# Second cross-attention of a decoder: value products in pairs of steps, preparation in another order, four score banks

**Profile.** The page is one execution under the profiler, slowest core; times in us unless marked ns, Lnnn a source line. Parts: engine busy times, 40 slices in busy tenths (PEclk is TensorE's granted clock), DMA queues, the critical chain, the costliest instruction groups (busy, mean ns, idle before and its releaser), DMA issues. The chain is left out here.

```text
span 2688.9 us, 43379 instructions
## 1 busy us (share of the span) xinstructions
PE 2544.2 (95%) x13772; PEld 1805.1 (67%) x13772; DVE 1683.0 (63%) x3282; ACT 1346.2 (50%) x2306; POOL 953.8 (35%) x569
## 2 busy tenths in 40 slices
PE   8889999999999999999999979769999999999898
PEld 8767777777777777777777768544454544544676
DVE  5756665666666556666566568876767767674422
ACT  0345544554455445554454456414566565656554
POOL 1035555545554555455555612121121211211111
PEclk6699999999999999999999979868999999999899
DMA  3020000000000000000000000023232322311000
GB/s 97 1 92 23 1 23 23 22 0 23 22 23 0 22 23 22 5 18 22 23 11 0 1 0 1 0 82 102 69 89 55 78 65 68 88 44 34 1 4 9
DMA packets 24810, 86.39 MB, mean 32 GB/s; under 512 B 8233, under 2 KB 10726, under 8 KB 24070
## 3 DMA queue, kind: packets, MB, share of 16 engines
q1 hardware_dynamic: 24250, 84.98, 12.2%
q10 hardware_dynamic: 432, 0.07, 0.0%
HBM read 48.61 MB, written 0.82 MB: 18 GB/s over the span
## 5 line engine op out<-in xcount | busy, mean ns | idle before, releaser
L975 POOL TENSOR_TENSOR acc<-acc,p 120x800 f32<-120x800 f32 (+1 forms) x320 | 607.4, 1898 | 535.9 <-ACT p L913 527.7
L826 PE MATMUL pvb<-p,ctxN 120*128 120x400 f32 (+1 forms) x1536 | 582.2, 501 | 4.2 <-DVE oraw L1065 3.1
L1052 DVE TENSOR_TENSOR p<-ring,krs 120x800 f32<-120x800 f32 (+1 forms) x384 | 378.4, 987 | 267.2 <-PE ring L816 240.3
L892 ACT ACTIVATE sq<-knb 120x512 f32<-120x512 f32 (+1 forms) x368 | 219.9, 597 | 549.1 <-PE knb L748 333.9
L2146 ACT ACTIVATE c_p<-c_ring 120x400 f32<-120x400 f32 (+1 forms) x768 | 344.6, 501 | 270.9 <-PE c_ring L2068 270.9
L913 ACT ACTIVATE p<-p,bias 120x800 f32<-120x800 f32 (+1 forms) x384 | 366.9, 957 | 152.9 <-DVE p L1052 151.6
L826 PEld LDWEIGHTS pvb<-p,ctxN 120*128 120x128 f32 (+1 forms) x1536 | 289.0, 189 | 149.6 <-ACT p L913 4.8
L2258 DVE TENSOR_REDUCE c_mx<-c_aux 128x1 f32<-128x480 f32 (+3 forms) x624 | 358.2, 646 | 3.8 <-PE c_aux L2050 0.9
L814 PE MATMUL ring<-qp_high,ctx_high 128*120 128x400 f32 (+1 forms) x768 | 336.7, 438 | 8.1 <-DVE p L1052 8.1
L2068 PE MATMUL c_ring<-c_qstack,c_kstack 97*120 97x400 f32 (+1 forms) x768 | 251.0, 408 | 24.2 <-ACT c_p L2146 16.8
L816 PE MATMUL ring<-qp_high,ctx_low 128*120 128x400 f32 (+1 forms) x768 | 264.8, 345 | 0.0
(11 more groups left out here) (288 smaller groups left out, 3939.1 us busy)
## 6 DMA issues: line engine op xcount, KB each, us to landing
c_kstack<-c_khigh SPq DMA_DIRECT2D x128, 180.5 KB, 3.8
ctx_in<-in_ctxT SPq DMA_DIRECT2D x16, 722.0 KB, 4.2
c_ctxT<-in_ctxT SPq DMA_DIRECT2D x16, 722.0 KB, 4.1
c_kstack<-c_klow SPq DMA_DIRECT2D x64, 180.5 KB, 3.7
ctxN<-in_ctxN SPq DMA_DIRECT2D x16, 720.0 KB
w_up<-in_w_up SPq DMA_DIRECT2D x2, 2048.0 KB
w_down<-in_w_down SPq DMA_DIRECT2D x1, 2048.0 KB
w_down<-in_w_down SPq DMA_DIRECT2D x1, 1024.0 KB
```

Source lines behind the costliest of these rows:

```text
L826: t = pe.matmul(pvb[:, a, 0:4 * L], ctxN[u][0:rows(c), c, :], p[s % 4][0:rows(c), a * 4 * L:(a + 1) * 4 * L], start=(c == 0), stop=(c == C ...
L975: pool.tensor_tensor(acc[half][0:r, :], acc[half][0:r, :], p[s % 4][0:r, :], ALU.add).then_inc(s_acc, 1)
L1052: dve.tensor_tensor(p[s % 4][0:r, :].rearrange("p (a h l) -> p a h l", a=2, h=4), ring[0:r, 2 * (i % 2):2 * (i % 2) + 2, 0:4 * L].rearrang ...
```

**Old kernel.**

| what | value |
|---|---|
| median of 3 runs | 2694.13 us (2689.01 to 2697.79) |
| the profiled execution: time, span of the core | 2690.65 us, 2688.9 us |
| granted TensorE clock, mean over the span | 0.952 |
| TensorE, VectorE, ScalarE, GpSimd busy in the span | 95%, 63%, 50%, 35% |
| score matmuls of the stage (c_ring, 97x400) | 768, mean 408 ns |
| value matmul records of the stage (c_pvb, 120x200) | 3072, mean 345 ns |
| maxima: matmuls (c_aux, bf16), reductions on VectorE | 624, mean 387 ns; 624, mean 646 ns |
| exponentials of the stage (c_p) | 768, mean 501 ns |

**Computes.**

```python
# B, TQ, TK = 16, 100, 1444; H = 16, DH = 8 (second layer's xattn)
...
x = _layernorm(x + _L1_xattn_ref(x, ctx_1024, L1_xattn_Wq, L1_xattn_bq, L1_xattn_Wk, L1_xattn_bk,
                                 L1_xattn_Wv, L1_xattn_bv, L1_xattn_Wo, L1_xattn_bo), axis=-1)
# per head: softmax((x Wq + bq)(ctx Wk + bk)^T / sqrt(8)) (ctx Wv + bv), heads joined, then Wo and bo
...
```

**Patch.** Two value groups of `weigh` run one behind the other in every odd step (for the steps three and two back), and none in even steps. Both halves of the value sums lie in one PSUM bank instead of two, and the score ring has four banks instead of three; a score matmul waits for the exponential four banks back. The plan is written by names: queries in step 0, keys in steps 1, 3 and 8, values in steps 1, 2 and 5, tail units in steps 2, 4 and 6, the maxima in steps 3 to 20 and by thirds of the context, their turn in step 21. A step that begins with a keys unit does it before its scores on TensorE, and ScalarE empties the keys before that step's exponentials. The bf16 copy of the keys is made by thirds.

```diff
+    RING = 4
+    SUMS = [slice(256 * half, 256 * half + 2 * L) for half in range(2)]
...
-        ring = n.ps("c1_ring", SLOTS)
-        pvb = n.ps("c1_pvb", 2)
+        ring = n.ps("c1_ring", RING)
+        pvb = n.ps("c1_pvb", 1)
...
-        plan = {0: [0], 1: [1], 2: [2, 3], 3: [4, 5], 4: [6, TURN_SUMS], 5: [LAST_V, TURN_CAT], 6: [OUT], 21: [TURN]}
-        FIRST, AFTER = 6, 20
-        for i in range(3 * TILES):
-            plan.setdefault(FIRST + i * (AFTER - FIRST) // (3 * TILES), []).append(MAXIMA + i)
+        plan = {0: ["queries four", "queries"], 1: ["keys 0", "values 0"], 2: ["values 1", "sums"],
+                3: ["keys 1"], 4: ["turn cat"], 5: ["values 2"], 6: ["out"], 8: ["keys 2"], 21: ["turn maxima"]}
+        MAXIMA_BY = [0, 0, 0, 1, 3, 4, 6, 9, 10, 12, 15, 17, 20, 22, 24, 27, 29, 32, 34, 37, 39]
+        for i in range(3 * TILES):
+            step = [at for at, by in enumerate(MAXIMA_BY) if by <= i][-1] + 1
+            plan.setdefault(step, []).append(f"maximum {i}")
...
-                if not (isinstance(b, int) and b == 0 and s == 0):
-                    pe.wait_ge(s_exp, 2 * (NS * b + s) - 1)
                 for a in range(2):
                     g, i = 2 * half + a, 2 * s + a
-                    t = pe.matmul(ring[0:r, i % SLOTS, 0:4 * L], kstack[u][0:STACK + 1, g, off(c):off(c) + r],
+                    if not (isinstance(b, int) and b == 0 and s < 2):
+                        pe.wait_ge(s_exp, 2 * (NS * b + s) + a + 1 - RING)
+                    t = pe.matmul(ring[0:r, i % RING, 0:4 * L], kstack[u][0:STACK + 1, g, off(c):off(c) + r],
...
-                if c == 0 and not (isinstance(b, int) and b == 0):
-                    pe.wait_ge(s_take, 2 * b + half - 1)
+                if c == 0 and not (isinstance(b, int) and b == 0 and half == 0):
+                    pe.wait_ge(s_take, 2 * b + half)
...
-                    t = pe.matmul(pvb[32 * q:32 * q + 32, half, 0:2 * L],
+                    t = pe.matmul(pvb[32 * q:32 * q + 32, 0, SUMS[half]],
...
-                    first = max(0, len(units) - 2)
+                    first = max(1 if units and units[0] in KEYS else 0, len(units) - 2)
                     for i in units[:first]:
                         do(b, 1 - u, i)
                     score(b, u, s)
                     for i in units[first:first + 1]:
                         do(b, 1 - u, i)
-                    if s >= LAG:
-                        weigh(b, u, s - LAG)
-                    elif tail:
-                        weigh(b - 1, 1 - u, NS - LAG + s)
+                    for back in range(LAG + 1, LAG - 1, -1) if s % 2 else ():
+                        if s >= back:
+                            weigh(b, u, s - back)
+                        elif tail:
+                            weigh(b - 1, 1 - u, NS + s - back)
...
+                    for third in range(3):
+                        if prep and place[f"keys {third}"] in plan.get(s, []):
+                            keep_high(b, third)
...
-                    if prep and s < 3:
-                        keep_high(b, s)
                     if prep and s == 2:
                         keep_high_queries(b)
-                        narrow(b)
+                    for third in range(3):
+                        if prep and place[f"keys {third}"] in plan.get(s - 1, []):
+                            narrow(b, third)
```

More of the change, by code:

```diff
@@ L1921, in cross_attention_1 @@
         s_half = n.sem("c1_s_half")
[L1925 to L1928, removed]
+        plan = {0: ["queries four", "queries"], 1: ["keys 0", "values 0"], 2: ["values 1", "sums"],
[4 more added lines that the diff above has]
+            plan.setdefault(step, []).append(f"maximum {i}")
+        names = [name for s in range(NS) for name in plan.get(s, [])]
+        place = {name: i for i, name in enumerate(names)}
+        plan = {s: [place[name] for name in plan[s]] for s in plan}
+        UNITS = len(names)
+        QALL, QT, TURN = place["queries four"], place["queries"], place["turn maxima"]
+        KEYS = {place[f"keys {j}"]: j for j in range(3)}
+        VALUES = {place[f"values {j}"]: j for j in range(3)}
+        MAXIMA = {place[f"maximum {j}"]: j for j in range(3 * TILES)}
+        LAST_KEYS, LAST_MAXIMUM = place["keys 2"], place[f"maximum {3 * TILES - 1}"]
+        TURN_SUMS, TURN_CAT, OUT = place["sums"], place["turn cat"], place["out"]
         TAIL = [TURN_SUMS, TURN_CAT, OUT]
@@ L1940, in counts @@
                 return 1
-            return {TURN_SUMS - 1: 2, LAST_V: 3}.get(i, 1)
-        plan = {0: [0], 1: [1], 2: [2, 3], 3: [4, 5], 4: [6, TURN_SUMS], 5: [LAST_V, TURN_CAT], 6: [OUT], 21: [TURN]}
-        FIRST, AFTER = 6, 20
-        for i in range(3 * TILES):
-            plan.setdefault(FIRST + i * (AFTER - FIRST) // (3 * TILES), []).append(MAXIMA + i)
+            return 2 if i + 1 in TAIL else 1
         first_plan = [i for i in range(UNITS) if i not in TAIL]
@@ L1974, in stack_keys @@
             def stack_keys(b, u):
-                sp.wait_ge(s_ufree, unit(b - 1, QALL))
+                sp.wait_ge(s_ufree, unit(b - 1, LAST_KEYS) + 1)
                 for g in range(4):
@@ L1996, in _ @@
                     b = 2 * i + u
-                    sp.wait_ge(s_unit, unit(b - 1, LAST_V) + 1)
+                    sp.wait_ge(s_unit, unit(b - 1, LAST_KEYS) + 1)
                     load(b + 2, u)
@@ L2015, in do @@
                 bank = i % SLOTS
-                if i < 3:
-                    lo, hi = THIRDS[i]
+                if i in KEYS:
+                    lo, hi = THIRDS[KEYS[i]]
                     t = pe.matmul(aux[:, bank, 0:hi - lo], k["wk2"][:, :], ctxT[u][:, lo:hi], start=True, stop=True)
@@ L2042, in do @@
                     t = pe.matmul(aux[0:L, bank, 0:D], catT[:, :], k["wo2T"][:, :], start=True, stop=True)
-                elif i < TURN:
-                    t_, part = (i - MAXIMA) // 3, (i - MAXIMA) % 3
+                elif i in MAXIMA:
+                    part, t_ = MAXIMA[i] // TILES, MAXIMA[i] % TILES
                     lo, hi = THIRDS[part]
-                    if i == MAXIMA:
-                        pe.wait_ge(s_k16, b + 2)
+                    if t_ == 0:
+                        pe.wait_ge(s_k16, 3 * (b + 1) + part + 1)
+                    if MAXIMA[i] == 0:
                         pe.wait_ge(s_q16, b + 2)
@@ L2116, in _, with keep_high @@
         def _(act):
-            def keep_high(b, i):
-                if i == 0 and not (isinstance(b, int) and b == -1):
+            def keep_high(b, third):
+                if third == 0 and not (isinstance(b, int) and b == -1):
                     act.wait_ge(s_stack, 12 * 16 * (b + 1))
-                    act.wait_ge(s_k16, b + 1)
-                lo, hi = THIRDS[i]
+                    act.wait_ge(s_k16, 3 * (b + 1))
+                lo, hi = THIRDS[third]
+                i = place[f"keys {third}"]
                 act.wait_ge(s_unit, unit(b, i) + 1)
@@ L2131, in keep_high_queries, with narrow @@
                 act.activation(qparts[:, :, :], qall[:, :, :], ACT.Copy).then_inc(s_qhigh, 1)
[L2133 to L2137, removed]
+            def narrow(b, third):
+                if not (isinstance(b, int) and b == -1):
+                    act.wait_ge(s_ufree, unit(b, 0))
+                act.wait_ge(s_high, 3 * (b + 1) + third + 1)
+                lo, hi = THIRDS[third]
+                act.activation(k16[:, lo:hi], khigh[:, lo:hi].bitcast(F32), ACT.Copy).then_inc(s_k16, 1)
             def batch(b, u, nth, prep=True, tail=True):
@@ L2145, in batch @@
                     for a in range(2):
-                        act.activation(p[s % 4][0:r, a * 4 * L:(a + 1) * 4 * L], ring[0:r, (2 * s + a) % SLOTS, 0:4 * L],
+                        act.activation(p[s % 4][0:r, a * 4 * L:(a + 1) * 4 * L], ring[0:r, (2 * s + a) % RING, 0:4 * L],
                                        ACT.Exp).then_inc(s_exp, 1)
-                    if prep and s < 3:
-                        keep_high(b, s)
                     if prep and s == 2:
                         keep_high_queries(b)
-                        narrow(b)
-            for i in range(3):
-                keep_high(-1, i)
+                    for third in range(3):
+                        if prep and place[f"keys {third}"] in plan.get(s - 1, []):
+                            narrow(b, third)
             keep_high_queries(-1)
-            narrow(-1)
+            for third in range(3):
+                keep_high(-1, third)
+                narrow(-1, third)
             batches(act, batch)
@@ L2211, in take @@
                 j = b + 1
-                if i < 3:
-                    lo, hi = THIRDS[i]
-                    dve.wait_ge(s_high, 3 * j + i + 1)
+                if i in KEYS:
+                    lo, hi = THIRDS[KEYS[i]]
+                    dve.wait_ge(s_high, 3 * j + KEYS[i] + 1)
                     dve.scalar_tensor_tensor(out=klow[:, lo:hi], in0=bank[:, 0:hi - lo], scalar=k["bk2"][:, 0:1],
```

(8 more changed lines are left out.)

**Effect.** Faster: a run takes 2.4% less time than it did.

The kernel after took 2627.85 us (2623.97 to 2630.6), the kernel before 2693.91 us: ratio 0.9755, 95% interval 0.9733 to 0.9776, 66 us less. From the first to the last score matmul the stage took 593.6 us (1828.6 to 2422.2) instead of 660.7; the rest of the profiled execution took 2.5 us more, which is less than executions of one kernel differ by. From 1842 us to the last score matmul the granted clock stood at full level, 2.4 GHz, in both stages.

A forecast was written before the change was run, and what follows sets the result against it. It took TensorE to bound the kernel; joins 3.0, fourth bank 0.7 and spread maxima 0.5 sum to 4.2 us a batch, over 15.7 batches about 65 us off 2694: 2630 us, 2592 to 2672 in 8 of 10 cases.

The forecast's parts named there:

- seams: Second cross-attention, value groups: TensorE's weight load idles 0.21 us before a group and 0.32 us behind it.
- TensorE sets the pace: Second cross-attention: TensorE, busy 604.62 of 628 us, bounds the batch; VectorE is busy 437.63 us.
- later floor: VectorE after the change: its 28.0 us a batch must fit in 36, most in steps 3 to 20, limiting the gain.
- Joins 3.0 us a batch, 0.25 in each of 12 pairs, fourth bank 0.7: Value groups: half of 0.53 us saved per joined pair; scores: four banks let them start an exponential earlier.
- Spreading the maxima 0.5 us: Maxima over 18 steps: shorter wait for VectorE, 6.5 us a batch, mostly covering TensorE's columns; gain 0.5 us.
- Preparation moves, and I give it nothing: Preparation units within the batch: moving them to other steps was given no gain.
- The way in which the forecast could fail: Steps 20, 21 and next 0: waits for VectorE and row transfer, joins save nothing; 1 us a batch more, 2710 us.
- The multiplication: Whole stretch: 4.2 us saved a batch, times 628 / 40.1 or 15.7 batches, gives about 65 us.

**Why the prediction came near, and which of its steps did not hold.**

The forecast was 2630 us, with 2592 to 2672; 2627.85 us was measured, 66 us under the kernel before. The direction and the total were right, and what goes was named: idle time of TensorE's weight loads at the edges of the value groups (the forecast's "seams"), and TensorE's waits for exponentials. Most of the single terms were not right, and that their sum came within 3 us is in part luck.

**Main cause.** Joined value groups together with the fourth score bank, and a score that waits only for the exponential of its own bank, took most of the 66 us: all three put into the kernel before, with the old plan, gave 2641.6 us, 54 us less. That finer wait alone gave 17 us of these (2676.4 us); joins and it together on three banks 2681.8 us, so the joins added nothing; the other 37 us came with joins and the fourth bank together. Joins alone made 2703.5 us, 12 us slower. Four banks without joins, on the new plan, took 2670 us, against 2661 us on three; some 8 us of that is a wait which one bank for both halves of the sums brings. The joins take away idle weight loads at the groups' edges, on the new plan with three banks 119.6 to 50.1 us in 15 batches. But on three banks the fourth of two steps' scores waits some 0.75 us for an exponential, the joined group behind it waits too, and waits for ScalarE rise from 31.2 to 68.7 us. With four banks they are 30.9 us. In one batch, kernel by kernel: before 41.97 us, with the finer wait 41.45, with joins and the fourth bank as well 39.36, with the new order of the preparation 39.60, and with the maxima spread, the kernel after, 38.08.

**"TensorE sets the pace": failed for 14 of 24 steps.** In steps 6 to 19 VectorE did: 39 reductions at 0.576 us are 22.4 us, and these steps took 22.43 us. Joins and four banks on the old plan took TensorE's busy time there from 22.43 to 21.74 us and left the steps at 22.48. The forecast had VectorE's 28.0 us a batch (29.2 by the right length of a batch) only as a later floor over the whole batch, not as the pace of the stretch into which the reductions were packed. With six reductions moved out VectorE no longer filled these steps: they took 21.4 to 21.5 us on three banks, VectorE busy 19.8 to 20.0 of them, and joins with four banks brought them to 20.49. The Trainium skill, "VectorE: DVE Perf Modes", section "The perf-mode tier table", says that a reduction runs at the basic rate whatever its source. The reductions here all read PSUM, where the trace agrees in so far as each takes 0.57 to 0.58 us for 480 or 484 columns in every kernel; no run here reads another source.

**"Joins 3.0 us a batch, 0.25 in each of 12 pairs, fourth bank 0.7": total too high, and wrongly placed.** The forecast added 3.7 us from two separate gains. Joins and fourth bank were worth 2.1 us as a pair on the old plan (41.45 to 39.36, the finer wait in both) and 2.0 on the new (40.05 to 38.08). The finer wait, which the forecast did not price, was worth another 0.5. On the old plan nothing of this came from steps 6 to 19; with the finer wait 2.0 us came from steps 0 to 5 and 0.7 from steps 20 to 23.

**"Spreading the maxima 0.5 us": too small.** With the maxima packed into steps 6 to 19 again and all else kept, the kernel took 2648.4 us: 20 us more, or 1.5 us a batch (39.60 to 38.08). Six reductions left steps 6 to 19, which fell from 24.01 to 20.49 us, and the other ten steps took 2.0 us more.

**"Preparation moves, and I give it nothing": near.** With joins, four banks and maxima packed, the new order gave 39.60 us a batch (2648.4 us), the old one 39.36 (2641.6 us). Without joins and on three banks, the new plan gave 2661.1 us; 17 of these 31 us come with each score's waiting for its own bank, alone (2676.4 us).

**The way in which the forecast could fail is real.** It was told as the last maximum directly before the turn of the maxima, so that every batch waits there for VectorE and then for the transfer of the row. The turn's weight load did wait for VectorE, 16.0 us in 15 batches; for the transfer a score load waited once, 0.3 us. Steps 20 to 23 took 5.71 us after, 4.89 before, and 4.33 with the maxima packed. It costs a part of what the spread gives and did not decide.

**The multiplication.** The batch was read as 40.1 us, because a step 2 was taken for a step 1; it is 41.97 us. The gain is 3.9 us a batch, not 4.2, in 15 batches that prepare the next one: 58 us. The rest came from a place the forecast did not look at: the last batch, which prepares nothing, went from 29.7 to 21.4 us between the first and the last of its steps. Misses of both signs cancelled: the total is better than the steps that led to it.

What stays open: the fourth bank without joins was not run on the old plan, where scores and value groups still waited some 80 us for exponentials with the finer wait, so how much of the 37 us it would give without joins there is not shown. And of the remaining 14 us of the new plan without joins, the parts of the order of keys and queries and of the spread were not separated.

**What to carry to other kernels.**

Find the pace stretch by stretch: where one engine's rows follow each other without a gap, as the reductions here, savings on another engine are only gained outside that stretch. Work moved out of it shortens it (by 3.5 us here, for six reductions of 0.576 us), but can cost a part of that where it goes (2.0 us here). A longer burst on one engine may need a deeper buffer on the other side, as the joined groups needed the fourth score bank; price the two together, since either may be worth nothing, or less, alone. And check a period on rows of the same instruction, batch after batch, before multiplying.

**What the runs showed of the hardware.**

All three kernels with joined value groups on three score banks lost the full clock now and then inside the stage; the kernels before and after, and those here without joins or with four banks, kept it from 1843 us on. The kernel with joins and the new plan on three banks had three such places, and this is one (the last three numbers are the clock, the DMA share and GB/s):

```profile
2111.00:2115.00 4.00, 3.59 (x25) 2.34 (x25) 0.00 (x0) 2.31 (x6) 0.00 (x0) 0.61 0.53 187
```

Just ahead TensorE's loads had waited 1.05 us for VectorE at the turn of the maxima and 0.75 us for ScalarE. The batches with such a place took 41.2 us instead of 39.6 to 39.8. With the joins alone put into the kernel before, 7 us ran at a mean clock of 0.51 and that batch took 45.2 us instead of 42.2; the loads just ahead had waited 0.94 us for ScalarE twice. So the half level, 1.2 GHz, came behind such pauses. But the same two pauses of 1.05 and 0.75 us stand two batches earlier, at 2029.90 and 2032.17 us, and the clock stayed full behind them: that the pauses are the cause is not shown.
